# Attention over user histories: keys and scores share a ring of three PSUM banks, projections get three of their own

## The diff under test

Eight PSUM banks are given out anew. Before: a ring of four for projections and scores, two for keys, two for spreads. After: three for projections (`hist_ps`), a ring of three for keys and scores (`ring_ps`), two for spreads. Keys are made one bank after the other, and relu reads one bank after the other; each key bank waits for the taker three places back in the ring. `OTHER` names the second quad of each superblock's first and fourth unit instead of its second and third, up to superblock 12 instead of 13 (26 quads instead of 28), with ScalarE's sum three units after its copy instead of two, and GpSimd takes them a unit later. The last layers use other banks.

```diff
--- before.py
+++ after.py
@@ -23,7 +23,7 @@
 SB_QUADS = 8
 SB_UNITS = SB_QUADS // 2
 UNIT_PAIRS = 4
-RING_BANKS = 4
+HIST_BANKS = 3
 FIRST_HALVED = 2
 SB_START = (*range(0, UNITS - SB_UNITS, SB_UNITS), UNITS - 4, UNITS - 2, UNITS)
 SUPERBLOCKS = len(SB_START) - 1
@@ -38,14 +38,18 @@
 SCORE_AT = SB_UNITS + KEY_LAG
 SCORED_IN = {SB_START[j] + SCORE_AT: j for j in range(LAST - 1)}
 
+RING_BANKS = 3
+
+
 def ring_order():
 
     for unit in range(UNITS):
-        yield "quad", 2 * unit
-        yield "quad", 2 * unit + 1
-        if unit in SCORED_IN:
-            yield "score", SCORED_IN[unit]
-    yield "score", LAST - 1
+        yield "keys", 2 * unit
+        yield "keys", 2 * unit + 1
+        if unit + KEY_LAG in SCORED_IN:
+            yield "score", SCORED_IN[unit + KEY_LAG]
+        if unit == UNITS - 2:
+            yield "score", LAST - 1
     yield "score", LAST
 
 
@@ -58,9 +62,9 @@
 COPIES = 3
 TILE_ROWS = 8
 
-OTHER = tuple(2 * (start + k) + at for start in range(0, 56, SB_UNITS) for k, at in ((1, 1), (2, 1)))
+OTHER = tuple(2 * (start + k) + at for start in range(0, 52, SB_UNITS) for k, at in ((0, 1), (3, 1)))
 COPIES_HELD = 2
-SUM_LAG = 2
+SUM_LAG = 3
 
 FREE_AT = UNITS - DELAY
 
@@ -146,19 +150,18 @@
         table_loader = sb("table_loader", [1, 1])
         result = sb("result", [1, 2, HALF])
 
+        hist_ps = psum("hist_ps", [128, HIST_BANKS, 512])
         ring_ps = psum("ring_ps", [128, RING_BANKS, 512])
-        key_ps = psum("key_ps", [128, 2, 512])
         attn_ps = psum("attn_ps", [128, 2, 512])
         w1 = param("w1").rearrange("p (c n) -> p c n", c=3)
 
         def ring_bank(kind, n):
             return ring_ps[:, RING_AT[kind, n] % RING_BANKS, :]
 
-        z1_banks = RING_AT["quad", QUADS - 2] % RING_BANKS
-        z1 = ring_ps[:, z1_banks:z1_banks + 2, 0:HALF]
+        z1_at = RING_AT["keys", 2 * UNITS - 2] % RING_BANKS
+        z1 = ring_ps[:, z1_at:z1_at + 2, 0:HALF]
         z2, z3, z4 = (bank.rearrange("p (h n) -> p h n", h=2)
-                      for bank in (ring_bank("score", LAST - 1)[0:HID2], ring_bank("score", LAST - 1)[0:HID3],
-                                   ring_bank("score", LAST)[0:1]))
+                      for bank in (hist_ps[0:HID2, 2, :], hist_ps[0:HID3, 2, :], ring_bank("score", LAST)[0:1, :]))
 
         def superblock(unit):
             j = sum(start <= unit for start in SB_START) - 1
@@ -171,11 +174,7 @@
             return 2 * (g - others_before(g))
 
         def attn_banks(unit):
-            return key_ps if unit > FREE_AT and (unit - FREE_AT) % 2 == 1 else attn_ps
-
-
-        def key_banks(unit):
-            return ring_ps[:, z1_banks:z1_banks + 2, :] if unit == UNITS - 1 else key_ps
+            return hist_ps if unit > FREE_AT and (unit - FREE_AT) % 2 == 1 else attn_ps
 
         warmup_cleared = sem("warmup_cleared")
         early_landed = sem("early_landed")
@@ -355,7 +354,7 @@
                 if j == 1:
                     constants()
                 for n, g in enumerate(OTHER):
-                    if SB_START[j] <= g // 2 < SB_START[j + 1]:
+                    if SB_START[j] - 1 <= g // 2 < SB_START[j + 1] - 1:
                         multiply(n)
 
         @block.scalar
@@ -364,12 +363,11 @@
                 act.wait_ge(key_ready, unit + 1)
 
                 wait(act, scored, unit // SB_UNITS - 1)
-                banks = key_banks(unit)
-                for at in range(2):
-                    g = 2 * unit + at
-                    for v in range(2):
-                        act.activation(hidden[:, g % HID_SLOTS, v, :], banks[:, v, at * SEQ:(at + 1) * SEQ], ACT.Relu,
-                                       bias=query[:, 2 * g + v:2 * g + v + 1]).then_inc(relu_done, 1)
+                for v in range(2):
+                    for at in range(2):
+                        g = 2 * unit + at
+                        act.activation(hidden[:, g % HID_SLOTS, v, :], ring_bank("keys", 2 * unit + v)[:, at * SEQ:(at + 1) * SEQ],
+                                       ACT.Relu, bias=query[:, 2 * g + v:2 * g + v + 1]).then_inc(relu_done, 1)
 
             def copy_spread(n):
                 act.wait_ge(attn_spread, OTHER[n] // 2 + 1)
...
@@ -465,32 +463,23 @@
                                             start=True, stop=True)
                 product.then_inc(query_product, 1)
                 for h in range(2):
-                    product = pe.matmul(key_ps[64 * h:64 * h + 64, 0, 0:HALF], param("wi"),
+                    product = pe.matmul(ring_ps[64 * h:64 * h + 64, 0, 0:HALF], param("wi"),
                                         candT[:, h, :, :].rearrange("f g v -> f (g v)"), start=True, stop=True)
                 product.then_inc(cand_product, 1)
 
             def whole_project(g):
                 pe.wait_ge((first_quad_landed, batch_landed[0])[g], 16)
                 for h in range(2):
-                    product = pe.matmul(ring_bank("quad", g)[64 * h:64 * h + 64, 0:QCOLS], param("wi"),
+                    product = pe.matmul(hist_ps[64 * h:64 * h + 64, g, 0:QCOLS], param("wi"),
                                         history[:, 0, h, 2 * g:2 * g + 2, :].rearrange("f p s -> f (p s)"),
                                         start=True, stop=True)
                 product.then_inc(hist_ready, 1)
-
-            def wait_bank(kind, n):
-                at = RING_AT[kind, n] - RING_BANKS
-                if at >= 0:
-                    before, m = RING[at]
-                    if before == "quad":
-                        pe.wait_ge(masked_summed, 2 * (m + 1))
-                    else:
-                        pe.wait_ge(max_ready, m + 1)
 
             def half_project(g, half):
                 unit, at = divmod(g, 2)
                 rows = slice(64 * half, 64 * half + 64)
                 for h in range(2):
-                    product = pe.matmul(ring_bank("quad", g)[64 * h:64 * h + 64, 0:QCOLS], param("wi", rows),
+                    product = pe.matmul(hist_ps[64 * h:64 * h + 64, g % HIST_BANKS, 0:QCOLS], param("wi", rows),
                                         history[rows, unit % LOAD_SLOTS, h, 2 * at:2 * at + 2, :].rearrange("f p s -> f (p s)"),
                                         start=(half == 0), stop=(half == 1), skip_group_check=True)
                 product.then_inc((half_projected, hist_ready)[half], 1)
@@ -501,31 +490,37 @@
                 if at == 0 and g < QUADS:
                     pe.wait_ge(batch_landed[unit % LOAD_SLOTS], 16 * (unit // LOAD_SLOTS + 1))
                 if g < QUADS:
-                    wait_bank("quad", g)
+                    wait(pe, masked_summed, 2 * (g - HIST_BANKS + 1))
                     half_project(g, 0)
                 if g > FIRST_HALVED:
 
                     pe.wait_ge(half_projected, g - FIRST_HALVED)
                     half_project(g - 1, 1)
+
+            def wait_bank(kind, n):
+                at = RING_AT[kind, n] - RING_BANKS
+                if at >= 0:
+                    left, m = RING[at]
+                    if left == "keys":
+                        pe.wait_ge(relu_done, 2 * (m + 1))
+                    else:
+                        pe.wait_ge(max_ready, m + 1)
 
             def keys(unit):
                 first = 2 * unit % KEPT_SLOTS
                 pe.wait_ge(masked_summed, 4 * (unit + 1))
-
-                if unit < UNITS - 1:
-                    wait(pe, relu_done, 4 * unit)
-                banks = key_banks(unit)
-
-                for j in range(2):
+                for v in range(2):
+                    wait_bank("keys", 2 * unit + v)
+                for v in range(2):
                     for h in range(2):
-                        product = pe.matmul(banks[64 * j:64 * j + 64, h ^ j, 0:QCOLS], key_weights(h),
-                                            kept[64 * h:64 * h + 64, first:first + 2, h ^ j, :], start=True, stop=True)
+                        j = h ^ v
+                        product = pe.matmul(ring_bank("keys", 2 * unit + v)[64 * j:64 * j + 64, 0:QCOLS], key_weights(h),
+                                            kept[64 * h:64 * h + 64, first:first + 2, v, :], start=True, stop=True)
                 product.then_inc(key_ready, 1)
 
             def score(j):
                 start, end = SB_START[j], SB_START[j + 1]
                 pe.wait_ge(relu_done, UNIT_PAIRS * end)
-
                 wait_bank("score", j)
                 bank = ring_bank("score", j)
                 for k in range(end - start):
...
@@ -663,7 +657,7 @@
                 for u in range(2):
                     col = 2 * g + u
                     dve.scalar_tensor_tensor(out=kept[:, g % KEPT_SLOTS, u, :], in0=item[:, :], scalar=pair_len[:, col:col + 1],
-                                             in1=ring_bank("quad", g)[:, u * SEQ:(u + 1) * SEQ], op0=ALU.is_lt, op1=ALU.mult,
+                                             in1=hist_ps[:, g % HIST_BANKS, u * SEQ:(u + 1) * SEQ], op0=ALU.is_lt, op1=ALU.mult,
```

(5 more changed lines are left out.)

## The program it belongs to

```python
cand = candidate_features @ Wi + bi                  # 512 x 64
hist = history_features @ Wi + bi                    # 512 x 200 x 64
hidden = relu((cand @ Wq)[:, None, :] + hist @ Wk)
scores = where(seq < history_length, hidden @ Wv, -1e9)
attn = softmax(scores, axis=1)
interest = einsum('bs,bse->be', attn, hist)
avg = sum(hist * mask, axis=1) / lens
x = concatenate([interest, cand, avg], axis=1)
# three layers of batch norm and relu (128, 64, 32), then
return sigmoid(x @ Wo + bo)
```

## Where the time went without the edit

| | |
|---|---|
| time before, median of 3 runs (lowest to highest) | 209.96 us (209.46 to 210.76) |
| the profiled execution, its span | 210.29 us, 208.3 us |
| TensorE matmul busy | 198.2 us, 95% |
| VectorE busy | 162.1 us, 78% |
| ScalarE busy | 136.5 us, 66% |
| GpSimd busy | 97.8 us, 47% |
| DMA, mean over the span | 258 GB/s |
| granted TensorE clock, mean | 0.986 |

### One profiled run, no edit

The page is one execution under the profiler, slowest core; times in us unless marked ns, Lnnn a source line. Parts: engine busy times, 40 slices in busy tenths (PEclk is TensorE's granted clock), DMA queues, the critical chain, the costliest instruction groups (busy, mean ns, idle before and its releaser), DMA issues.

```text
span 208.3 us, 7517 instructions
## 1 busy us (share of the span) xinstructions
PE 198.2 (95%) x2628; PEld 92.7 (44%) x2628; DVE 162.1 (78%) x971; ACT 136.5 (66%) x444; POOL 97.8 (47%) x152
## 2 busy tenths in 40 slices
PE   7899999999999999999999999999999999996864
PEld 3334445445444544454544545454545454342430
DVE  1458569797969797888979796978789797979950
ACT  2225566676778586767767776858687776778533
POOL 7900062685444463636264444536362636445800
PEclk9999999999999999999999999999999999999995
DMA  6999999797969898897979697879879792000000
GB/s 190 394 425 416 413 412 363 262 322 249 347 222 331 276 310 305 269 333 258 308 259 332 239 343 242 292 300 317 317 262 327 232 334 117 5 3 2 0 3 2
DMA packets 10231, 53.80 MB, mean 258 GB/s; under 512 B 1105, under 2 KB 2001, under 8 KB 10194
## 3 DMA queue, kind: packets, MB, share of 16 engines
q1 hardware_dynamic: 9906, 52.95, 71.7%
q10 hardware_dynamic: 288, 0.37, 0.6%
HBM read 53.32 MB, written 0.00 MB: 256 GB/s over the span
## 4 chain that ended last, share of the span: by engine, by line
PE 84%; DVE 4%; DMA 4%; issue 2%; ACT 2%; POOL 1%; SPq 1%; DVEq 0%; ACTq 0%; POOLq 0%
PE ring_ps L493 41%; PE key_ps L521 23%; PE ring_ps L534 11%; PE attn_ps L554 6%; DMA history<-history_dram 4%; DVE scratch L680 2%; DVE kept L665 1%; PE ring_ps L593 1%; PE ring_ps L567 1%; PE ring_ps L585 1%; ACT hidden L371 1%; ACT x L401 1%; PE ring_ps L579 1%; ACT result L413 0%; SPq L251 0%
## 5 line engine op out<-in xcount | busy, mean ns | idle before, releaser
L665 DVE SCALAR_TENSOR_TENSOR kept<-item,lens,ring_ps 128x200 f32<-128x200 f32 x256 | 95.6, 420 | 28.5 <-PE ring_ps L493 19.1
L493 PE MATMUL ring_ps<-history,params 64*64 64x400 f32 x1008 | 113.7, 503 | 0.2
L371 ACT ACTIVATE hidden<-key_ps,query 128x200 f32<-128x200 f32 x252 | 87.2, 429 | 39.3 <-PE key_ps L521 39.3
L680 DVE CUSTOM_DVE_ANT_0 scratch<-attn_ps,kept 128x200 f32<-128x200 f32 x184 | 57.2, 362 | 1.6 <-PE attn_ps L554 1.6
L521 PE MATMUL key_ps<-kept,params 64*64 64x400 f32 x504 | 56.3, 512 | 0.3 <-DVE kept L665 0.2
L323 POOL TENSOR_TENSOR product_sb<-spread_copy,kept 128x400 f32<-128x400 f32 x28 | 29.0, 1036 | 55.9 <-ACT spread_copy L377 55.9
L493 PEld LDWEIGHTS ring_ps<-history,params 64*64 64x64 f32 x1008 | 41.5, 132 | 28.7 <-issue 25.7
L521 PEld LDWEIGHTS key_ps<-kept,params 64*64 64x64 f32 x504 | 16.2, 131 | 34.8 <-DVE kept L665 28.9
L534 PE MATMUL ring_ps<-hidden,wv_rows 128*32 128x200 f32 x512 | 25.3, 336 | 1.5 <-ACT hidden L371 1.5
L554 PEld LDWEIGHTS attn_ps<-parts,spread 64*64 64x64 bf16 x480 | 14.3, 106 | 26.8 <-issue 10.9
L302 POOL TENSOR_SCALAR attn<-weights,inv_sum 128x200 f32<-128x200 f32 x17 | 7.4, 433 | 36.3 <-DVE inv_sum L695 36.3
(11 more groups left out here) (73 smaller groups left out, 86.7 us busy)
## 6 DMA issues: line engine op xcount, KB each, us to landing
history<-history_dram SPq DMA_DIRECT2D x63, 800.0 KB, 5.2
history<-history_dram SPq DMA_DIRECT2D x2, 400.0 KB, 4.9
candT<-candidates_dram SPq DMA_DIRECT2D x1, 256.0 KB, 5.7
params<-parameters_dram SPq DMA_DIRECT2D x1, 248.5 KB, 12.3
params<-parameters_dram ACTq DMA_DIRECT2D x1, 226.5 KB, 2.5
lens_raw<-lengths_dram ACTq DMA_DIRECT2D x1, 136.5 KB, 3.9
probability<-result SPq DMA_DIRECT2D x1, 2.0 KB
```

The costliest lines, as they stand in the source:

```text
L371: act.activation(hidden[:, g % HID_SLOTS, v, :], banks[:, v, at * SEQ:(at + 1) * SEQ], ACT.Relu, bias=query[:, 2 * g + v:2 * g + v + 1]).t ...
L493: product = pe.matmul(ring_bank("quad", g)[64 * h:64 * h + 64, 0:QCOLS], param("wi", rows), history[rows, unit % LOAD_SLOTS, h, 2 * at:2 * ...
L665: dve.scalar_tensor_tensor(out=kept[:, g % KEPT_SLOTS, u, :], in0=item[:, :], scalar=pair_len[:, col:col + 1], in1=ring_bank("quad", g)[:, ...
L680: dve.tensor_tensor_reduce(scratch[:, at, v, :], banks[:, at, v * SEQ:(v + 1) * SEQ], kept[:, q % KEPT_SLOTS, v, :], 1.0, 0.0, ALU.mult, A ...
```

## A guess before measuring

The keys' wait for the whole relu was taken to bound the steady part, another loop being close. Saving 7 us there and 1 us early, less about 0.5 us at the end, gave 202.5 us, range 198.5 to 207.

## Measured

Run time went down by 1.3%.

The changed kernel takes 207.56 us (median of 4 runs, 206.91 to 208.21) against 209.95 us: 0.9874 of the time before, 95% interval 0.9836 to 0.9912. The profiled execution took 207.76 us with a span of 205.7 us, 2.6 us less than before. The ratios compare fast executions alone; of the four with the shorter split (experiment 1) one, at 205.47 us, was slow, and its median counts it. Each experiment's ratio is to executions of the kernel before made beside it (209.99 us for experiments 1, 2, 3 and 5, 210.31 us for 4 and 6).

A forecast was written before the change was run, and what follows sets the result against it.

The forecast's parts named there:

- The step that the keys set the pace: Steady part: keys wait for relu of the whole unit before, a 2.49 us loop; finer release makes it about 1.8 us.
- what the second loop leaves: Steady superblock: 6.24 us score to spread untouched, remaining 5.08 us lose two waits; about 10.8 us, 0.5 saved, fourteen times.
- The path of the second loop: From a score's start over maximum, exponent and split to the spread that waits for its parts: 6.24 us.
- The early gain of 1 us: Units before the first spread may give 1 us more.
- The end gives back 0.5 us: End: last keys wait for the relu before them and VectorE sums two quads more; about 0.5 us lost.
- The rival, three banks for projections: Projections wait for a masked sum one quad younger, 0.7 us twice a superblock: 219 us; slower by over 1%: chance 0.04.
- the other choice of quads: Summing other quads puts VectorE's heavy units where the score gives it time; no size of its own.

The follow-up runs named there:

- experiment 1: Changed kernel with GpSimd's split one step shorter (rounding to the second bf16 part left out): 203.22 us, 0.9633 of the time before.
- 2: Kernel before the change with the same GpSimd split step left out: 209.66 us, 0.9983.
- 3: Kernel before with only the key release made finer, bank by bank; two key banks, four ring banks and old quads stay: 207.47 us, 0.9886.
- 5: Changed kernel with VectorE's reciprocal of the lengths moved to unit 1 and the averages cut into four parts of 58 columns: 210.37 us, 1.0019.
- 4: Changed kernel with the choice of quads for ScalarE and GpSimd undone: 212.33 us, 1.0135.
- 6: Changed kernel with only VectorE's reciprocal of the lengths moved from behind unit 3 to unit 1: 207.14 us, 0.9849.

## Review

### Why the forecast had the mechanism right and its size wrong

The forecast was 202.5 us, from 198.5 to 207, by a sum of 7 us in the steady part, 1 us early, and 0.5 us given back at the end. The kernel got faster and took 207.56 us.

- **The main cause of the outcome.** Before the change two loops were nearly tied. In the loop of keys, relu and next keys a unit's keys waited until relu had read all keys of the unit before; it made a superblock (four units, from one score to the next) of 11.32 us. The other goes from a score over the next projection, its masked sums, the reciprocal and GpSimd's split of the weights to the spread, and over TensorE's work to the next score; it took 11.04 us. The change loosened the first, and the second took over with 0.28 us gained. Two runs that leave one step out of GpSimd's split show it: in the kernel before this changed nothing (209.66 us, a superblock of 11.30 us), in the changed kernel it took the time to 203.22 us (10.68 us a superblock).

- **The step that the keys set the pace, though the profile named VectorE: right.** With keys and relu going bank by bank, each bank released by itself and no bank more, the kernel before took 207.47 us, within the intervals the same as with the whole change, and a superblock of 11.13 us.

- **The step that failed: what the second loop leaves.** The forecast took the stretch from the spread to the next score, 5.08 us, and subtracted two waits of 0.25 us, for 0.5 us a superblock and 7 us in all. TensorE's rows of the kernel before hold only one there:

```profile
109.76 0.84 PE L493 MATMUL ring_ps<-history,params 64*64 64x400 f32 x8
...
112.01 0.98 PE L493 MATMUL ring_ps<-history,params 64*64 64x400 f32 x8
...
112.96 0.90 PE L521 MATMUL key_ps<-kept,params 64*64 64x400 f32 x8
```

  The keys at 112.96 start 0.95 us after their projection (112.01), where streaming takes 0.67 to 0.69 us. The keys at 110.48 start just 0.72 us after theirs (109.76). What TensorE lost between the keys at 107.99 and those at 110.48 stood ahead of the spread at 109.57: the projection before it, at 108.68, was through at about 109.35 by that length, and the spread waited 0.22 us for the split. So the stretch behind the spread fell by 0.31 us, to 4.77, and score to spread rose from 6.24 to 6.27. That is 0.28 us a superblock, fourteen times 3.9 us, where 7 were forecast. A wait that lies ahead of the join with the other chain was counted as if it lay behind it.

- **The path of the second loop: misread, though its length was right.** The forecast led it over the maximum and the exponent. In the changed kernel the exponent's sum is there at 104.39 us, but the reciprocal that needs it starts at 104.85, behind two masked sums in VectorE's program; in the kernel before these times are 105.92 and 106.51. So some 0.5 us of this chain come from VectorE's order of work; no run has changed that order.

- **The early gain of 1 us: not there.** The keys ran ahead as forecast (the third keys at 16.64 us instead of 17.43), until VectorE's reciprocal of the lengths, 1.75 us long, held a projection for 1.21 us; the first score came at 24.01 us instead of 23.91. With the reciprocal moved to VectorE's idle time the stretch from first keys to first score was 1.46 us shorter, though the time of the whole kernel (207.14 us) can't be told from that of the change.

- **The end gives back 0.5 us: the sum too small, the place wrong.** From the last score of a four-unit superblock to the end nothing moved (25.56 us and 25.53). The loss came just before it: that score's interval is 12.25 us instead of 11.56, 1.21 us over the steady 11.04 where the kernel before had 0.25 over its own. In it VectorE makes the averages (0.64 and 0.40 us) beside four sums that GpSimd no longer takes, and a projection waits 1.09 us. The two shares were not separated: with three quarters of the averages made elsewhere the interval was 11.86 us.

- **The rival, three banks for projections, was half there.** It cost nothing in the steady part, where the projections follow the spread after 0.19 and 0.17 us as before. With the old choice of quads put back, and with it their old places in ScalarE's and GpSimd's programs, the projections followed after 0.38 and 0.48 us, the superblock took 11.52 us and the kernel 212.33 us. So the forecast's sentence that the other choice of quads puts VectorE's heavy units where the score gives them time held. What it left out is that three banks also bear less of a long piece of VectorE's work.

The sum by the traces: 14 x 0.28 = 3.9 us gained in the steady part, less 0.96 in the last of these intervals (1.21 against 0.25 over the steady value), 0.20 in single superblocks (0.34 and 0.07 over it after, 0.21 before), 0.10 at the first score and 0.03 at the end is 2.6 us, the distance between the spans. Against the 7.5 us of the forecast, 3.1 us are missing in the steady part, 1.1 early, and the rest at the end and in single superblocks.

### What to carry to other kernels

When a loop is to be loosened, walk the next chain through the same rows and subtract only waits that lie on it: a wait ahead of a join that comes late anyway is already paid. Here two loops 2.5% apart (11.32 and 11.04 us) looked like one in the profile; shortening a step of the second, in both kernels, told them apart in two runs. And a ring that loses a bank should be held against the longest single piece of work of the engine that empties it, not only against its average load.

### What the runs showed of the hardware that was not expected

A VectorE operation with both tensor inputs in SBUF stood still here while GpSimd multiplied. In the run that cut VectorE's averages into parts of 58 columns and spread them over the kernel, the two operations of a part took 1.01 and 0.95 us where they started 0.1 us behind GpSimd's pair of multiplies. The last part, of the same size, took 0.44 us where it started 0.36 us before the end of a multiply (at 179.60 us), and 0.22 us with GpSimd idle. The masked sums, whose second input comes from PSUM, kept their 0.42 us beside the same kind of GpSimd work (109.00 to 111.04 us in the changed kernel). The Trainium skill, "SBUF — State Buffer", section "Who interferes with whom", says that a VectorE instruction with two SBUF inputs contends with a GpSimd instruction that reads SBUF, and calls the pair of ports that they share an exclusive lock. The trace agrees: the operations of 1.01 and 0.95 us ended with GpSimd's two multiplies (2.02 us together). So the three parts that met such a pair cost more than the averages in one piece, which took 0.46 and 0.40 us in the kernel before.
